# Two graph layers: VectorE's order at the beginning of a pass, the last pass's comparisons and statistics, and who finishes the output rows

### Which function is being tuned?

```python
h = jnp.maximum(_layernorm(x, axis=-1), 0.0)
# _L1_gnn_ref(h, adj, W, a, gamma, beta): H = 4, D = 32
h = (x @ W).reshape(N, H, D)
si = jnp.einsum('nhd,d->nh', h, a1)
sj = jnp.einsum('nhd,d->nh', h, a2)
e = si[:, :, None] + sj.T[None, :, :]
e = jnp.where(e > 0, e, ALPHA * e)            # ALPHA = 0.2
e = jnp.where(adj[:, None, :] > 0, e, NEG_INF)
attn = jax.nn.softmax(e, axis=-1)
out = jnp.einsum('nhm,mhd->nhd', attn, h).reshape(N, H * D)
mu, var = out.mean(axis=-1, keepdims=True), out.var(axis=-1, keepdims=True)
return gamma * (out - mu) * jax.lax.rsqrt(var + LN_EPS) + beta
# and the kernel's output: x = x + that
```

### What does the change do?

VectorE's program of a pass (`pair`) is written in a new order for every pass but the first; the split of the fourth quarter of a head's values (highs, rests, middles, lows) moves by one pair of units. In the last pass VectorE compares in eight units and not ten, the row statistics of the first half are taken in two pieces, and the scales stand ahead of the last XORs, which stand between the output groups. ScalarE's square root for the first half stands behind all its comparisons. Output group 2 goes from GpSimd to VectorE.

```diff
+        LAST_UNITS = (1, 3, 5, 7, 9, 11, 13, 15)
-        FIRST_GROUPS, POOL_GROUPS, VECTOR_GROUPS, SHARED_GROUPS = (0, 1), (2, 3), (4,), (5, 6, 7)
+        FIRST_GROUPS, POOL_GROUPS, VECTOR_GROUPS, SHARED_GROUPS = (0, 1, 2), (3,), (4,), (5, 6, 7)
...
-            V1_HIGHS.update({at + 5: (h, 0), at + 7: (h, 1), at + 10: (h, 2), at + 11: (h, 3)})
-            V1_RESTS.update({at + 5: (h, 0), at + 7: (h, 1), at + 10: (h, 2), at + 11: (h, 3)})
-            V1_MIDDLES.update({at + 6: (h, 0), at + 9: (h, 1), at + 11: (h, 2), at + 12: (h, 3)})
-            V1_LOWS.update({at + 6: (h, 0), at + 9: (h, 1), at + 11: (h, 2), at + 12: (h, 3)})
-            V1_PRODUCTS[at + 10] = (h, 3)
+            V1_HIGHS.update({at + 5: (h, 0), at + 7: (h, 1), at + 10: (h, 2), at + 12: (h, 3)})
+            V1_RESTS.update({at + 5: (h, 0), at + 7: (h, 1)})
+            V1_MIDDLES.update({at + 6: (h, 0), at + 9: (h, 1), at + 11: (h, 2), at + 13: (h, 3)})
+            V1_LOWS[at + 6] = (h, 0)
...
+        def units_of(w):
+            return LAST_UNITS if w == 2 * HEADS - 1 else DVE_UNITS
...
-                        if (h, g, jj) == (HEADS - 1, 1, PAIRS - 1):
-                            deviation(0)
...
+            deviation(0)
             normalise(0, FIRST_GROUPS + POOL_GROUPS)
...
+                elif jj == 0:
+                    near(0)
+                    compare_second(h, g, 0, 1)
+                    compare_second(h, g, 1, 1)
+                    flip_far(*before, NU - 2)
+                    flip_far(*before, NU - 1)
+                    near(1)
+                elif jj == 1:
+                    near(0)
+                    sums(*before)
+                    near(1)
+                    if g == 0:
+                        v1_low(dve, h, 1)
+                elif jj == 2:
+                    take(0)
+                    take(1)
+                    flip_far(h, g, 1)
+                    if g == 0:
+                        v1_first_rest(dve, h, 2)
+                    flip_far(h, g, 3)
+                elif jj == 3:
+                    take(0)
+                    fin_factors(*before)
+                    take(1)
+                    if g == 0:
+                        v1_low(dve, h, 2)
+                        v1_product(nc.vector, dve, h, 3)
+                elif jj == 4:
+                    take(0)
+                    fin_both(*before)
+                    take(1)
+                    fin_den(*before)
+                    if g == 0:
+                        v1_first_rest(dve, h, 3)
+                elif jj == 5:
+                    take(0)
+                    fin_reciprocal(*before)
+                    fin_add_lone(*before)
+                    take(1)
+                    if g == 0:
+                        v1_low(dve, h, 3)
+                    fin_rows(*before)
+                elif w == 2 * HEADS - 1 and jj == PAIRS - 1:
+                    take(0)
+                    dve.wait_ge(o_stats, 1)
+                    mean_variance(dve, o_raw, o_aggr, 0, GB, 0)
+                    take(1)
+                    scales(0)
...
                         if (h, g, jj) == (H, 1, 5):
                             dve.wait_ge(head_out, 2 * HEADS - 1)
-                            statistics(0)
+                            row_statistics(0, range(GB // 2))
+                        if (h, g, jj) == (H, 1, 6):
+                            row_statistics(0, range(GB // 2, GB)).then_inc(o_stats, 1)
...
-            scales(0)
-            flip_far(H, 1, NU - 2)
-            flip_far(H, 1, NU - 1)
             dve.wait_ge(gb_in, 16)
             dve.wait_ge(o_x1[0], 16)
-            for k, n in enumerate(FIRST_GROUPS):
-                dve.wait_ge(o_norm, n + 1)
-                scaled_rows(n)
-                finished_rows(n, k + 1)
+            first_group(0)
+            flip_far(H, 1, NU - 2)
+            first_group(1)
+            flip_far(H, 1, NU - 1)
+            first_group(2)
             sums(H, 1)
```

More of the change, by code:

```diff
@@ L466, in row_free @@
                 sp.wait_ge(cmp_act, (w + 1) * NU)
-                sp.wait_ge(cmp_dve, (w + 1) * DVE_CMPS)
+                sp.wait_ge(cmp_dve, w * DVE_CMPS + len(units_of(w)))
                 sp.wait_ge(rest_used, w * NU + NU - 2 + 2)
@@ L704, in compare_unit @@
                         act.wait_ge(x1_stored[k], 16 * (NT // 2))
-                for p in range(1 if n in DVE_UNITS else 2):
+                for p in range(1 if n in units_of(2 * h + g) else 2):
                     last = compare_block(h, g, n, p)
@@ L928, in keep_near @@
                 dve.wait_ge(cmp_act, u + 1)
-                if 2 * jj + k in DVE_UNITS:
-                    dve.wait_ge(cmp_dve, (2 * h + g) * DVE_CMPS + DVE_UNITS.index(2 * jj + k) + 1)
+                mine = units_of(2 * h + g)
+                if 2 * jj + k in mine:
+                    dve.wait_ge(cmp_dve, (2 * h + g) * DVE_CMPS + mine.index(2 * jj + k) + 1)
                 nc.vector.tensor_tensor(unit_u32[slot(u)], unit_u32[slot(u)], adjacency(g, jj, k),
@@ L1190, in second_half @@
                 half_quarter(1)
[L1192 to L1254, removed]
@@ L1256, in statistics, with row_statistics @@
-            def statistics(g):
-                for n in range(GB):
+            def row_statistics(g, rows):
+                for n in rows:
                     last = nc.vector.bn_stats(o_raw[:, n, :], hx[:, g * GB + n, 0:D])
-                last.then_inc(o_stats, 1)
-                dve.wait_ge(o_stats, g + 1)
-                mean_variance(dve, o_raw, o_aggr, g * GB, GB, 7 * g)
+                return last
             def scales(g):
@@ L1270, in scales, with pair, take, near @@
                     .then_inc(o_bias_made, 1)
+            def pair(h, g, jj):
+                w = 2 * h + g
+                at = w * PAIRS + jj
+                before = ((h, 0) if g else (h - 1, 1)) if h + g > 0 else None
+                if jj == 0:
+                    dve.wait_ge(srow_in[g], h * 16 + 16)
+                if at == 3:
+                    for n in range(2):
+                        dve.wait_ge(x1_stored[n], 16 * (NT // 2))
+                def take(k):
+                    if 2 * jj + k in units_of(2 * h + g):
+                        compare_second(h, g, jj, k)
+                    keep_near(h, g, jj, k)
+                def near(k):
+                    keep_near(h, g, jj, k)
+                if not before:
+                    if at * 2 >= EARLY:
+                        take(0)
+                    if at == 0:
+                        first_quarter()
+                        second_half()
+                        row_exponents()
+                        v1_product(nc.vector, dve, 0, 1)
+                    if at == 2:
+                        v1_low(dve, *V1_LOWS[at])
+                    if at == 1:
+                        near(1)
+                    elif at * 2 >= EARLY:
+                        take(1)
[9 more added lines that the diff above has]
+                    sums(*before)
+                    near(1)
+                    if g == 0:
[30 more added lines that the diff above has]
+                elif w == 2 * HEADS - 1 and jj == PAIRS - 1:
+                    take(0)
+                    dve.wait_ge(o_stats, 1)
+                    mean_variance(dve, o_raw, o_aggr, 0, GB, 0)
+                    take(1)
+                    scales(0)
+                else:
+                    take(0)
+                    take(1)
+                if not before and jj == 2:
+                    flip_far(h, g, 1)
+                    flip_far(h, g, 3)
+                if at in V1_LOWS and at > 2:
+                    v1_low(dve, *V1_LOWS[at])
+                if at in V1_RESTS:
+                    v1_first_rest(dve, *V1_RESTS[at])
+                if not before and at in V1_PRODUCTS:
+                    v1_product(nc.vector, dve, *V1_PRODUCTS[at])
@@ L1288, in finished_rows, with first_group @@
                 nc.vector.tensor_tensor(o_x1_rows(n), o_rows(n), o_x1_rows(n), ALU.add).then_inc(o_made_dve, 1)
-            scales(0)
-            flip_far(H, 1, NU - 2)
-            flip_far(H, 1, NU - 1)
-            dve.wait_ge(gb_in, 16)
-            dve.wait_ge(o_x1[0], 16)
-            for k, n in enumerate(FIRST_GROUPS):
+            def first_group(k):
+                n = FIRST_GROUPS[k]
                 dve.wait_ge(o_norm, n + 1)
@@ L1298, in _ @@
                 finished_rows(n, k + 1)
+            dve.wait_ge(gb_in, 16)
+            dve.wait_ge(o_x1[0], 16)
+            first_group(0)
[3 more added lines that the diff above has]
+            first_group(2)
             sums(H, 1)
@@ L1306, in _ @@
             dve.wait_ge(head_out, 2 * HEADS)
-            statistics(1)
+            row_statistics(1, range(GB)).then_inc(o_stats, 1)
+            dve.wait_ge(o_stats, 2)
+            mean_variance(dve, o_raw, o_aggr, GB, GB, 7)
             scales(1)
```

### Where does the old version spend its time?

How to read it: one execution, slowest core, us unless ns; L and a number is a source line. 1 busy time by engine, 2 the same in 40 slices (tenths; PEclk the granted TensorE clock), 3 DMA queues, 4 the chain that set the end, 5 groups by cost and what they waited for, 6 DMA issues and landing times.

```text
span 688.0 us, 22436 instructions
## 1 busy us (share of the span) xinstructions
PE 614.9 (89%) x9998; PEld 532.0 (77%) x9998; DVE 557.8 (81%) x950; ACT 499.3 (73%) x444; POOL 169.4 (25%) x218
## 2 busy tenths in 40 slices
PE   0889999999999985899999899998999998999970
PEld 0775666666666654899998898998998997998870
DVE  5885766646646667998998989989989989989988
ACT  0774654554654576999799797897997997997732
POOL 1000122222213222233232233223223322312330
PEclk9999999999999996999999999999999999999995
DMA  6874799998998502884895795876777866868862
GB/s 232 344 268 175 286 419 345 353 360 316 347 360 323 213 16 79 154 170 121 168 179 125 138 185 125 167 145 160 141 141 171 163 157 124 166 149 156 154 169 78
DMA packets 31711, 138.31 MB, mean 201 GB/s; under 512 B 3840, under 2 KB 8832, under 8 KB 22144
## 3 DMA queue, kind: packets, MB, share of 16 engines
q0 software_dynamic: 15360, 54.53, 40.4%
q1 hardware_dynamic: 15248, 81.93, 31.4%
q10 hardware_dynamic: 1008, 0.43, 0.2%
HBM read 82.28 MB, written 4.26 MB: 126 GB/s over the span
## 4 chain that ended last, share of the span: by engine, by line
PE 61%; DVE 28%; ACT 5%; issue 3%; DMA 2%; SPq 0%; DVEq 0%; ACTq 0%
PE ps L1489 31%; PE ps L1411 23%; DVE arena_a L931 6%; DVE arena_b L1128 4%; DVE arena_a L922 4%; PE ps L1369 4%; ACT arena_a L694 3%; DVE arena_a L1116 2%; PE ps L1353 2%; DMA arena_b<-in_x_dram 2%; DVE arena_b L1116 1%; DVE arena_b L1143 1%; DVE arena_b L931 1%; DVE cent_hT L1258 1%; PE ps L1347 1%
## 5 line engine op out<-in xcount | busy, mean ns | idle before, releaser
L1489 PE MATMUL ps<-arena_b,arena_a 128*128 128x99 bf16 x6144 | 293.2, 208 | 16.8 <-DVE arena_a L931 12.8
L1489 PEld LDWEIGHTS ps<-arena_b,arena_a 128*128 128x128 fp8e4 x6144 | 280.3, 98 | 23.6 <-DVE arena_a L931 15.2
L694 ACT ACTIVATE arena_a<-arena_a,nsj 128x2048 int8<-128x2048 f32 x128 | 245.6, 1991 | 19.2 <-PE ps L1489 19.2
L1411 PE MATMUL ps<-arena_b,adjT 128*128 128x388 bf16 x1024 | 174.4, 327 | 1.5 <-DVE arena_b L895 1.5
L1411 PEld LDWEIGHTS ps<-arena_b,adjT 128*128 128x128 fp8e4 x1024 | 99.0, 97 | 67.8 <-issue 1.8
L592 ACT ACTIVATE adjT<-ps 128x1024 uint16<-128x1024 uint16 x64 | 62.4, 1020 | 93.0 <-PE ps L1369 92.9
L931 DVE TENSOR_TENSOR arena_a<-arena_a,adjT 128x1024 uint32<-128x1024 uint32 x96 | 116.3, 1224 | 11.3 <-ACT arena_a L694 4.8
L539 POOL DMA_DIRECT2D arena_a<-adjT x80 | 77.3, 966 | 149.4 <-PE ps L1489 149.4
L1489 PE MATMUL ps<-arena_b 128*128 128x99 bf16 x2048 | 100.4, 207 | 5.1 <-DVE arena_b L931 4.5
L1489 PEld LDWEIGHTS ps<-arena_b 128*128 128x128 fp8e4 x2048 | 93.9, 97 | 6.3 <-DVE arena_b L931 6.3
L694 ACT ACTIVATE arena_b<-arena_a,nsj 128x2048 int8<-128x2048 f32 x48 | 92.5, 1991 | 0.8 <-PE ps L1489 0.8
(11 more groups left out here) (161 smaller groups left out, 474.5 us busy)
## 6 DMA issues: line engine op xcount, KB each, us to landing
arena_a<-in_adj_dram SPq DMA_DIRECT2D x64, 1024.0 KB, 7.2
arena_a<-adjT POOLq DMA_DIRECT2D x80, 512.0 KB, 6.1
arena_a<-si_rows SPq DMA_DIRECT2D x8, 1024.0 KB, 4.3
arena_b<-adjT POOLq DMA_DIRECT2D x16, 512.0 KB, 4.8
arena_b<-in_x_dram SPq DMA_DIRECT2D x4, 512.0 KB, 7.4
arena_b<-in_x_dram POOLq DMA_DIRECT2D x16, 128.0 KB, 6.0
x_rows<-arena_b POOLq DMA_DIRECT2D x16, 128.0 KB, 2.7
arena_a<-x_rows SPq DMA_DIRECT2D x2, 1024.0 KB, 5.6
```

Of the source, the lines that this page charges most:

```text
L694: return nc.scalar.activation(unit_i8[slot(u)][:, :, p], srow[g], ACT.Sign, scale=-1.0, bias=nsj[:, h, 2 * n + p:2 * n + p + 1])
L1411: last = nc.tensor.matmul(ps_l0[s % 2][B % 2], adj_f8[:, J // 2, B * P:(B + 1) * P, J % 2], v0[:, J, :], start=(J == 0), stop=(J == NB - 1))
L1489: return nc.tensor.matmul(ps_acc[:, n // 2, at:at + W1], unit_f8[slot(u)][:, n * P:(n + 1) * P, p], v1[:, group].rearrange("q s c -> q (s ...
```

### How long did it take before?

| what | before |
| --- | --- |
| time, median of 3 runs | 689.91 us |
| profiled execution, its own time | 689.83 us |
| profiled execution, span | 688.0 us |
| TensorE matmul busy | 614.9 us (89%) |
| VectorE busy | 557.8 us (81%) |
| ScalarE busy | 499.3 us (73%) |
| GpSimd busy | 169.4 us (25%) |
| granted TensorE clock, mean | 0.977 |

### Did it help?

Faster: a run takes 2.2% less time than it did.

The changed kernel takes 674.51 us (median of 4 runs, 673.85 to 674.97) against 689.58 us of the kernel before beside it: a ratio of 0.978, 95% interval 0.977 to 0.980, or 15.1 us less. The profiled execution took 674.07 us with a span of 672.3 us, 15.7 us less than before's span.

The account below looks back on a forecast made before the run. TensorE was taken to set the passes' time, lacking only VectorE's masks. Savings of 11 + 1.5 + 2 - 0.7 = 13.8 us gave 676.0 us, between 671.5 and 681.0 us.

Parts of the forecast that it names:

- the order would give back 11 us of the 14.5 us of waits at pass beginnings: At seven pass starts: VectorE loses about 2 us of idleness at each, so 11 of TensorE's 14.5 us of waits go.
- the passes that also split values would give less than their waits: Passes with value splits are nearly full on VectorE, so only 11 us of 14.5 us was taken off.
- the comparisons of units 1 and 3 would fill the gap: At a pass start, both comparisons go into VectorE's idle time, 1.64 us ahead of the XOR of unit 15.
- unit 3 needs only its mask behind the bank sums: At a pass start, only a masking is left for unit 3 behind the bank sums; no separate size given.
- the remaining order (finishing steps and value splits behind the masks): Within a pass, these come after the masks TensorE needs next; no separate size given.
- The last pass at 1.5 us: Two comparisons go to ScalarE and the statistics are split; 1.5 us of TensorE's 1.69 us wait at unit 12 goes.
- 2 us for one GpSimd group less: At the end, VectorE's addition of the halves took 1.65 us beside GpSimd's groups, 0.70 elsewhere; some 2 us come back.
- 0.7 us lost: At the end, the last XOR stands behind two output groups and a third group delays the bank sums: 0.7 us.
- the way to a slower kernel: Comparisons delay last far products, the first waits for its adding transfer; 0.5 us a start, 2 at end: 695 us; slower 0.04.

### Why was the prediction right, and where its terms were off?

The forecast of 676 us was 1.5 us above the measured 674.5 us, and right in direction.

The main cause is VectorE's idle time at the beginning of a pass. It stood up to 1.64 us ahead of the XOR of unit 15, which must wait until TensorE has used that unit. VectorE was busy for 274.5 us of the 295.5 us of six passes and TensorE waited for its masks and its bank sums, so idle VectorE time became pass time. In every other pass some 0.7 us of idle time stood ahead of the XOR of unit 14 too, 12.0 us in all ahead of XORs in six passes. The change puts two comparisons into that time. With VectorE's old order alone put back, the kernel took 686.1 us, 11.6 us of the 15.1 us gained. With only the two comparisons put back behind the XORs it took 683.4 us, and with only the two comparisons early, the rest of the order old, 676.3 us.

- That the order would give back 11 us of the 14.5 us of waits at pass beginnings: near in size, a little small, but its account of where the time lies was incomplete, so its closeness is partly luck. The six passes gave 11.7 us and the order's part in the last pass 0.8 us. The forecast had taken VectorE's masks as all that TensorE lacked. In the six passes the waits shown by the profile fell by only 7.9 us (13.3 to 5.4 us); 3.3 us more came out of TensorE's busy time (281.77 to 278.45 us for the same products), mostly from short gaps in which the first products of a pass wait for the bank sums, bank by bank.
- That the passes that also split values would give less than their waits, for which 3.5 us were held back without a row that sized them: these passes gave more than the others, 2.7 us (50.21 to 47.55 us) against 1.6 us (48.31 to 46.75 us), though they also kept more.
- That the comparisons of units 1 and 3 would fill the gap: right for unit 1, wrong for unit 3. With unit 1's comparison early and unit 3's behind the bank sums, the kernel took 675.1 us, and its six passes 284.2 us against 283.9 us. The gap ahead of the XOR of unit 15 was little more than one comparison long (1.64 us against 1.28 us), unit 3's comparison waits up to 0.5 us itself, for its slot to come free, and it delays the bank sums by 0.9 us. I had also named it a gain that unit 3 needs only its mask behind the bank sums; that alone brought nothing that can be told from the scatter.
- That the remaining order (finishing steps and value splits behind the masks) adds something: 1.7 us in the measured times, with the waits for the mask of unit 6 gone.
- The last pass at 1.5 us: its own edits gave 1.9 us (50.17 to 48.30 us with the old order). Leaving ten comparisons on VectorE cost 1.2 us, not through the mask of unit 12 but through the last XOR, for which TensorE then waited 2.15 us. How the other edits of that pass, the split statistics and the earlier scales, share the rest was not tried.
- The end, 2 us for one GpSimd group less and 0.7 us lost: the first is right, two VectorE instructions went from 1.65 and 1.13 us to 0.71 and 0.19 us. The loss is the mis-sized term: the third group did delay the bank sums by 0.5 us, but the earlier scales and groups let them start 0.5 us sooner, so they began 1.10 us after the last far product's start where it was 1.15 us. The end gave 1.9 us.
- Of the way to a slower kernel, in which the comparisons delay the XORs and the first far product waits for its adding transfer, only the last came: TensorE waited for an adding transfer three times, 1.5 us in all, and never for an XOR.

What GpSimd did to VectorE is in line with the Trainium skill, "SBUF — State Buffer", "SBUF: two separate sides", which says that a VectorE instruction with two SBUF inputs and a GpSimd instruction that reads SBUF exclude each other for the whole of whichever starts first. This trace agrees: with group 2 on GpSimd, VectorE's instruction of 128 x 16 elements lasted 1.13 us and ended at 659.13 us, just after GpSimd's addition ended at 659.09 us; with GpSimd done it took 0.19 us.

### What carries over to other kernels?

When one engine waits for a second that is itself nearly full, look for idle time on the second, not for its costliest instruction; work that already has its inputs and its buffer is put into the gap. Measure the gap first: once it is filled, the next piece moved there brings next to nothing. Here the first comparison of 1.28 us, moved into 1.6 to 2.3 us of gap, was worth 8.3 us over the kernel (683.4 to 675.1 us), and the second 0.6 us, which is within the scatter. A wait view is not the whole of what an engine lacks: its busy time for the same work shows the rest. At the tail, count what GpSimd runs beside VectorE's critical chain as time of that chain.

### What did the runs show of the hardware?

A wait of 2.15 us was followed by slower products. In the kernel with ten comparisons in the last pass, TensorE had run for 8.3 us at a granted clock of 1.00, that is 2.4 GHz, and then stood still for 2.15 us. The windows view around that:

```profile
640.00:648.30 8.30, 8.30 (x186) 8.15 (x183) 6.26 (x12) 5.11 (x14) 1.75 (x1) 1.00 0.59 112
648.30:650.45 2.15, 0.00 (x2) 0.03 (x2) 2.12 (x4) 1.48 (x4) 0.00 (x0) 1.00 0.44 84
650.45:652.00 1.55, 1.55 (x21) 1.55 (x22) 1.52 (x3) 0.00 (x0) 0.00 (x0) 0.56 0.88 285
652.00:655.05 3.05, 3.04 (x46) 2.89 (x44) 2.86 (x7) 0.00 (x0) 2.77 (x3) 0.67 1.00 329
```

The granted clock of the next 1.55 us was 0.56, mostly the level of 1.2 GHz, and 0.67 in the 3.05 us after it; the last 64 products took 4.60 us. In the changed kernel the same products ran at 1.00 in 3.00 us. The kernel itself lost little by it: its bank sums, which follow these products, took 4.35 us and not 3.90 us, and its end 23.05 us and not 22.86 us. This is one profiled execution, whose mean granted clock of 0.975 is the lowest of that kernel's four (the others 0.976 to 0.979), so it is not shown that the clock fell in each.

Shorter waits left the clock at 1.00: those of 0.3 to 1.4 us at pass beginnings in every pass of the kernel before, and also its wait of 1.69 us ahead of unit 12 in the last pass, behind which the windows view has

```profile
650.38:652.00 1.62, 1.62 (x36) 1.62 (x37) 1.51 (x2) 0.06 (x1) 0.00 (x0) 1.00 1.05 202
```
